# A graph network, LSTM and attention kernel: slots of the mixed stage reordered, the residual summed in TensorE, plain fp32 K and Q

### What is the reference?

```
h = relu(einsum('ts,bsh->bth', adj, x @ Wg0 + bg0))
h = relu(einsum('ts,bsh->bth', adj, h @ Wg1 + bg1))
for p in range(1, 5):
    nw = T // p
    wins = h[:, :nw * p, :].reshape(B * nw, p, H)
    last = lstm_last(Wih[p - 1], Whh[p - 1], bih[p - 1], bhh[p - 1], wins)
    h = h.at[:, arange(nw) * p + (p - 1), :].set(last.reshape(B, nw, H))
x = layernorm(x + h)

q, k, v = split(x @ W)                      # 4 heads of 32
scores = einsum('bhid,bhjd->bhij', q, k) / sqrt(32) + where(adj == 0, -inf, 0)
out = einsum('bhij,bhjd->bhid', softmax(scores), v)
return layernorm(x + out)
```

### Which lines change?

- K and Q are one fp32 matmul each from x1 transposed, and no longer three F32R matmuls; the split halves of x1 transposed and of the weights are gone from VectorE and GpSimd.
- The residual's transposes take the high and low half of the sequence as two F32R matmuls against an F32R identity that accumulate in PSUM, in place of GpSimd's h_sum and one transpose.
- ScalarE copies a group's product out in the slot of that product, and does the exponentials of a slot in that slot or behind the next step's cell activation, in place of one slot later.
- The LSTM state lies in the place of gate O and no longer of gate I.
- K, Q, V and the normalizations stand in other slots; the lead is 8 slots and no longer 10. The variance's epsilon is added on VectorE. x1 has four buffers, and y two.
- The LSTM weights of windows 2 to 4 are transposed at groups 6 to 16 of the graph layers through one bank. Plain steps on lane 0 use banks 0 to 3.
- In the stage of attention alone, TensorE issues scores ahead of weighed values, and VectorE scores ahead of attention.

```diff
-        s.at = GATES_LOW if lane == 1 and len(steps) < len(PLAIN) else GATES_HIGH
+        s.at = GATES_LOW if lane == 0 and len(steps) < len(PLAIN) else GATES_HIGH
-    HEAD = 10
+    HEAD = 8
-        WT_TURN = {2: [0], NG: [1], NG + 1: [2], NG + 2: [3, 4], NG + 3: [5, 6]}
-        WT_BANK = (4, AX, AX, H0, AX, H0, U)
+        WT_TURN = {2: [0], 6: [1], 8: [2], 10: [3], 12: [4], 14: [5], 16: [6]}
+        WT_BANK = (4,) + (GATES_HIGH + GATE_F,) * 6
...
         def _(pool):
...
-                nc.gpsimd.tensor_tensor(var_eps[:, norm], moments[:, norm, :, 1], eps[:], ALU.add).then_inc(eps_made[norm], 1)
-                pool.wait_ge(eps_made[norm], count)
...
-                    nc.gpsimd.tensor_tensor(x1t_lo[:], x1_t[:, g % 2], x1t_hi[:].bitcast(F32),
-                                            ALU.subtract).then_inc(x1t_lo_made, 1)
-                g = at_slot(n, 7)
+                g = at_slot(n, 6)
                 if g is not None:
                     inverse_deviation(0, g + 1)
-                g = at_slot(n, 10)
...
-                    nc.gpsimd.tensor_tensor(graphs_together(h_sum), graphs_apart(seq_hi[:, cols].bitcast(F32)),
-                                            graphs_apart(seq_lo[:, cols].bitcast(F32)), ALU.add).then_inc(hsum_made, 1)
...
         def _(act):
...
                 if gate == GATE_O:
-                    need(act, state_made, s.lane_done)
-                if gate == GATE_I and s.first:
                     need(act, state_lo_made, s.lane_done)
...
             for s in steps[len(PLAIN):]:
-                n = s.slots[0]
-                if n is not None:
-                    group_out(n - 1)
-                    transposed_out(n)
-                tanh_of_cell(s.before)
-                if n is not None:
-                    exponential(n - 1)
-                if not s.first and s.slots[1] is not None:
-                    n = s.slots[1]
-                    group_out(n - 1)
-                    exponential(n - 1)
-                    transposed_out(n)
-                for gate in FIRST_STEP if s.first else LATER_STEP:
-                    activate(s, gate)
+                a, b = s.slots[0], None if s.first else s.slots[1]
+                if a is not None:
+                    transposed_out(a)
+                tanh_of_cell(s.before)
+                if waiting is not None:
+                    exponential(waiting)
+                    waiting = None
+                if s.first:
+                    activate(s, GATE_I)
+                    activate(s, GATE_G)
+                    if a is not None:
+                        group_out(a)
+                    activate(s, GATE_O)
+                    waiting = a
+                else:
+                    if a is not None:
+                        group_out(a)
+                        exponential(a)
+                    if b is not None:
+                        transposed_out(b)
+                    activate(s, GATE_F)
+                    activate(s, GATE_I)
+                    activate(s, GATE_G)
+                    if b is not None:
+                        group_out(b)
+                    activate(s, GATE_O)
+                    waiting = b
...
         def _(pe):
...
-                    product(bank[:, dst], wqk_hi[:, of(1, D)], wqk_lo[:, of(1, D)], x1t_hi[:], x1t_lo[:], True, True,
-                            (x1t_lo_made, g + 1)).then_inc(k_made, 1)
+                    nc.tensor.matmul(bank[:, dst], wqkv[:, of(1, D)], x1_t[:, g % 2], start=True, stop=True).then_inc(k_made, 1)
...
-                        last = nc.tensor.transpose(halves[:, i // 2, of(i % 2)], h_sum[:, of(i)], ident[:])
+                        cols = slice(g * GC + i, (g + 1) * GC, GB)
+                        nc.tensor.matmul(halves[:, i // 2, of(i % 2)], seq_hi[:, cols], ident_r[:], start=True, stop=False)
+                        last = nc.tensor.matmul(halves[:, i // 2, of(i % 2)], seq_lo[:, cols], ident_r[:], start=False, stop=True)
...
                 transposed(n)
+                scores(n)
                 weighed(n)
-                scores(n)
                 group_product(n)
```

More of the change, by code:

```diff
@@ L132, in gnn_lstm_attention @@
         ident = sb("ident", [128, 128])
+        ident_r = sb("ident_r", [128, 128], F32R)
         adj_nat = sb("adj_nat", [T, T])
@@ L174, in gnn_lstm_attention @@
         x_res = part(shared, 0, 2)
-        h_sum = part(shared, 2, 1)[:, 0]
-        k_t = part(shared, 3, 1)[:, 0]
-        x1 = part(shared, 4, 3)
+        k_t = part(shared, 2, 1)[:, 0]
+        x1 = part(shared, 3, 4)
         q_t = part(shared, 7, 2)
@@ L185, in gnn_lstm_attention @@
         attended = part(shared, 25, 1)[:, 0].rearrange("p (n c) -> p n c", c=D)
-        y = part(shared, 26, 3)
-        out_tile = part(shared, 29, 2)
+        y = part(shared, 26, 2)
+        out_tile = part(shared, 28, 2)
         stats = sb("stats", [128, GB, 6])
+        var_eps = sb("var_eps", [128, 2, GB])
+        minus_half = sb("minus_half", [128, GB])
         moments = sb("moments", [128, 2, GB, 2])
-        var_eps = sb("var_eps", [128, 2, GB])
         rstd = sb("rstd", [128, 2, GB])
@@ L218, in gnn_lstm_attention @@
         consts_made = sem("consts_made")
+        ident_r_made = sem("ident_r_made")
         setup_mm = sem("setup_mm")
@@ L253, in gnn_lstm_attention @@
         mom_made = [sem(f"mom_made_{norm}") for norm in "12"]
-        eps_made = [sem(f"eps_made_{norm}") for norm in "12"]
+        var_made = [sem(f"var_made_{norm}") for norm in "12"]
         rstd_made = [sem(f"rstd_made_{norm}") for norm in "12"]
@@ L259, in gnn_lstm_attention @@
         x1t_out = sem("x1t_out")
[L260 to L263, removed]
         k_made = sem("k_made")
@@ L376, in _ @@
             sp.wait_ge(h1_lo, NG)
[L377 to L381, removed]
+            for g in range(-2, NG + 3):
+                if group(g + 2):
+                    need(sp, x1_made, g + 1)
+                    sp.dma_start(by_graph(x_res[:, g % 2]),
+                                 x[(g + 2) * GB:(g + 3) * GB].rearrange("b t d -> t b d")).then_inc(res_in[g % 2], 16)
+                if group(g - 2):
+                    sp.wait_ge(out_made, g - 1)
+                    if g - 2 == NG - 1:
+                        sp.wait_ge(last_out, 1)
+                    sp.dma_start(out[(g - 2) * GB:(g - 1) * GB].rearrange("b t d -> t b d"),
+                                 by_graph(out_tile[:, g % 2])).then_inc(stored[g % 2], 16)
                 if group(g + 1):
@@ L388, in _ @@
                         sp.dma_start(k_exp[rows, (g + 1) % 2, h % 2], k_t[rows]).then_inc(k_spread, 16)
[L389 to L395, removed]
             for n in range(2):
@@ L488, in slot_part @@
                     pool.wait_ge(shift_made[0], g + 1)
-                    need(pool, x1t_made, g - 2)
-                    need(pool, y_made, GB * (g - 2))
+                    need(pool, x1t_made, g - 3)
+                    need(pool, y_made, GB * (g - 3))
                     alone(pool)
-                    normalize(0, x1[:, g % 3], x_res[:, g % 2], x1_made)
-                g = at_slot(n, -10)
+                    normalize(0, x1[:, g % 4], x_res[:, g % 2], x1_made)
+                g = at_slot(n, -8)
                 if g is not None:
                     inverse_deviation(1, g + 1)
-                g = at_slot(n, -12)
-                if g is not None and g < NG - 2:
+                g = at_slot(n, -9)
+                if g is not None:
                     pool.wait_ge(shift_made[1], g + 1)
@@ L589, in group_out @@
                     need(act, v_made, g - 1)
-                    need(act, x1t_lo_made, g - 1)
                     nc.scalar.activation(x1_t[:, g % 2], src, ACT.Copy).then_inc(x1t_out, 1)
-                g = at_slot(n, -1)
+                g = at_slot(n, 3)
+                if g is not None:
+                    act.wait_ge(k_made, g + 1)
+                    need(act, k_spread, 16 * HEADS * g)
+                    nc.scalar.activation(k_t, src, ACT.Copy).then_inc(k_out, 1)
+                g = at_slot(n, 2)
+                if g is not None:
+                    act.wait_ge(q_made, g + 1)
+                    need(act, scores_made, GB * (g - 1))
+                    nc.scalar.activation(q_t[:, g % 2], src, ACT.Copy, scale=HD ** -0.5).then_inc(q_out, 1)
+                g = at_slot(n, 1)
                 if g is not None:
@@ L623, in _ @@
                         tanh_of_cell(s.before)
+            waiting = None
             for s in steps[len(PLAIN):]:
[L625 to L640 removed]
+                a, b = s.slots[0], None if s.first else s.slots[1]
[4 more added lines that the diff above has]
+                    exponential(waiting)
+                    waiting = None
+                if s.first:
[18 more added lines that the diff above has]
+                    waiting = b
+            for n in range(ALONE_FROM, LAST_SLOT):
+                if n > ALONE_FROM:
+                    group_out(n - 1)
```

(127 more changed lines are left out.)

65 lines of the change are left out of this document (11 added, 54 removed).

### Where does the old version spend its time?

How to read it: one execution, slowest core, us unless ns; L and a number is a source line. 1 busy time by engine, 2 the same in 40 slices (tenths; PEclk the granted TensorE clock), 3 DMA queues, 4 the chain that set the end, 5 groups by cost and what they waited for, 6 DMA issues and landing times.

```text
span 580.3 us, 9546 instructions
## 1 busy us (share of the span) xinstructions
PE 512.3 (88%) x3012; PEld 415.2 (72%) x3012; DVE 389.4 (67%) x934; ACT 362.5 (62%) x764; POOL 295.1 (51%) x394
## 2 busy tenths in 40 slices
PE   5999999678998988889988989998798989999982
PEld 4888888556876777667767867777666767777762
DVE  1566568866757778566766675776547688888764
ACT  1677776565756565447665766566456667777761
POOL 1254547743332244645452554755444488878634
PEclk9999999998999999789999999999999999999996
DMA  5411100100000000010010102010102013221121
GB/s 163 147 38 55 37 19 2 37 0 1 0 1 1 2 0 1 19 37 19 20 28 10 37 2 55 1 55 1 55 1 56 10 56 83 73 56 37 37 56 55
DMA packets 33025, 19.77 MB, mean 34 GB/s; under 512 B 1968, under 2 KB 30928, under 8 KB 32976
## 3 DMA queue, kind: packets, MB, share of 16 engines
q1 hardware_dynamic: 32480, 18.82, 11.6%
q10 hardware_dynamic: 496, 0.34, 0.3%
HBM read 10.76 MB, written 4.19 MB: 26 GB/s over the span
## 4 chain that ended last, share of the span: by engine, by line
PE 64%; DVE 13%; ACT 10%; issue 6%; POOL 4%; DMA 2%; SPq 1%; DVEq 0%; ACTq 0%; POOLq 0%
PE bank L856 9%; PE bank L852 9%; PE bank L1047 8%; PE bank L860 8%; PE bank L857 8%; PE bank L1016 6%; ACT lstm L540 5%; PE bank L1029 5%; DVE lstm L679 3%; DVE lstm L691 3%; PE bank L935 3%; PE bank L888 2%; ACT lstm L546 2%; POOL seq_lo L413 2%; PE bank L882 2%
## 5 line engine op out<-in xcount | busy, mean ns | idle before, releaser
L540 ACT ACTIVATE lstm<-bank,gate_bias 128x512 f32<-128x512 f32 (+1 forms) x252 | 146.9, 635 | 72.3 <-PE bank L888 35.0
L856 PE MATMUL bank<-seq_hi,wih_hi 128*128 128x512 f32 (+1 forms) x252 | 101.4, 402 | 10.2 <-ACT lstm L540 5.2
L413 POOL TENSOR_TENSOR seq_lo<-lstm,seq_hi 128x512 fp32r<-128x512 f32 (+1 forms) x36 | 44.4, 1233 | 111.9 <-DVE seq_hi L696 111.9
L413 POOL TENSOR_TENSOR state_lo<-lstm,state_hi 128x512 fp32r<-128x512 f32 (+1 forms) x36 | 41.8, 1161 | 109.9 <-DVE state_hi L696 109.9
L860 PE MATMUL bank<-seq_lo,wih_hi 128*128 128x512 f32 (+1 forms) x252 | 94.1, 374 | 2.3 <-POOL seq_lo L437 2.3
L857 PE MATMUL bank<-seq_hi,wih_lo 128*128 128x512 f32 (+1 forms) x252 | 93.8, 372 | 0.0
L580 ACT ACTIVATE shared<-shared,neg_max 128x128 f32<-128x128 f32 x256 | 81.4, 391 | 13.6 <-DVE neg_max L778 13.4
L691 DVE SCALAR_TENSOR_TENSOR lstm<-lstm 128x512 f32<-128x512 f32 (+1 forms) x72 | 47.8, 663 | 53.0 <-ACT lstm L546 52.9
L679 DVE SCALAR_TENSOR_TENSOR lstm<-lstm 128x512 f32<-128x512 f32 (+1 forms) x72 | 55.2, 767 | 28.1 <-ACT lstm L540 28.0
L1047 PEld LDWEIGHTS bank<-shared 128*128 128x128 f32 x512 | 64.6, 193 | 5.4 <-issue 3.2
L1047 PE MATMUL bank<-shared 128*128 128x64 f32 x512 | 65.8, 272 | 1.8 <-DVE shared L765 1.0
(11 more groups left out here) (92 smaller groups left out, 969.1 us busy)
## 6 DMA issues: line engine op xcount, KB each, us to landing
shared<-in_x SPq DMA_DIRECT2D x32, 256.0 KB, 2.8
shared<-shared SPq DMA_DIRECT2D x64, 64.0 KB, 2.0
out_x<-shared SPq DMA_DIRECT2D x16, 256.0 KB, 2.4
shared<-in_L_gnn_Wih SPq DMA_DIRECT2D x1, 768.0 KB, 4.9
shared<-in_L_gnn_Whh SPq DMA_DIRECT2D x1, 768.0 KB, 6.7
shared<-in_L_gnn_Wih SPq DMA_DIRECT2D x1, 256.0 KB, 3.0
wqkv<-in_L_gnn_W ACTq DMA_DIRECT2D x1, 192.0 KB, 4.5
w<-in_L_gnn_Wg ACTq DMA_DIRECT2D x1, 64.0 KB, 2.2
```

The source lines that it names most:

```text
L413: nc.gpsimd.tensor_tensor(lo, shaped(gates[:, s.lane, GATE_I], s.p), hi.bitcast(F32), ALU.subtract).then_inc(state_lo_made, 1)
L540: nc.scalar.activation(gates[:, s.lane, gate, 0:COLS[s.p]], bank[:, s.at + gate, 0:COLS[s.p]], ACT.Tanh, bias=gate_bias[:, n:n + 1], scale ...
L856: nc.tensor.matmul(dst, hi, x_hi, start=start, stop=False)
```

### How long did it take before?

| | |
|---|---|
| median of 3 runs | 582.16 us |
| profiled execution, own time | 582.04 us |
| its span in the trace | 580.3 us |
| TensorE matmul, busy | 512.3 us (88%) |
| VectorE, busy | 389.4 us (67%) |
| ScalarE, busy | 362.5 us (62%) |
| GpSimd, busy | 295.1 us (51%) |
| TensorE's share of the chain that ended last | 64% |

### Did it help?

The edit hardly moved the run time (-0.45%).

The changed kernel takes 579.46 us, the median of five runs (578.73 to 579.91), against 582.16 us: a ratio of 0.9955, with a 95% interval of 0.994 to 0.9969. It is faster by 2.7 us. The forecast was 571 us, 555 to 587: the direction was right, and the gain of 2.7 us a quarter of the 11 us that were forecast.

What follows compares the result with a forecast made beforehand. The prediction took TensorE to bound the kernel where the change acts. Its terms summed as 582 - 15 - 3 - 3 - 5 + 16 = 572 us, with a fuller clock 571 us, range 555 to 587.

Steps and rivals of the forecast that it cites:

- the order of the copies: Mixed stage: copies out of bank 0 and exponentials follow in their own slot, returning 15 of TensorE's 21 us idle.
- the waits for GpSimd's sum: Residual's transposes: TensorE's 3.1 us of waiting for h_sum goes, counted as 3 us saved.
- the gate banks: First plain LSTM step takes the free banks: 3 of the 5.2 us of products' waits for a gate's activation go.
- K and Q: On TensorE, 32 plain fp32 products take 35 us where 96 split products took 40.0: 5 us saved.
- the residual's products: On TensorE, 128 accumulating products at 0.20 us take 26 us where 64 transposes took 10.2: 16 us more.
- Which engine binds: Between 230 and 330 us, TensorE bounds the kernel, busy 89.5 of 100 us.
- the earlier weights: Earlier LSTM weight preparation only moves work within TensorE's time; no gain was counted.
- a fuller clock: Whole kernel: some fuller granted clock takes the sum from 572 to 571 us.

### Why was the prediction wrong?

The main cause of the small gain: the change took 25.3 us of idle time out of TensorE (68.0 to 42.7 us) and filled most of it with dearer TensorE work. The largest part is the residual's 128 new products, whose stationary operand is every fourth column of the sequence. With 128 neighbouring columns in its place, and nothing else changed, the kernel took 565.45 us in place of 579.46; the strided weight load alone costs 14 to 16 us, of which at least 11 stand at no fuller clock (568.29 us in the run whose granted clock, 0.975, was below the changed kernel's 0.977). The plain fp32 form of K and Q costs another 5 to 6.

The forecast added -15 us for the order of the copies, -3 for the waits for GpSimd's sum, -3 for the gate banks, -5 for K and Q and +16 for the residual's products. Its main failed steps are K and Q, with the wrong sign, and the order, with too large a gain; they put its sum 10 to 11 and 6 to 7 us too low. The residual's products were undersized as well, but so was the wait that they replace, and there the two errors more than cancel.

- **Which engine binds.** The forecast said that TensorE bounds the mixed stage. That held: 16 us taken from TensorE's products by the neighbouring columns showed as 14 to 16 us of time, 11 to 12 at a like clock.
- **The residual's products.** The forecast put 0.20 us on each new product and 0.16 on each old transpose: 16 us more for TensorE. From one start to the next a product takes 0.235 us and a transpose 0.11, so TensorE pays 128 x 0.235 - 64 x 0.11 = 23 us. The term was undersized, since the forecast did not look at how the operand lies in memory: the weight load takes 329 ns at a step of four fp32 elements and 192 ns without the step, and at 329 the load sets the pace. Widening the products to 256 columns changed nothing (579.31 us), so it is not their width.
- **What the old residual cost.** The forecast counted 3.1 us of waits for GpSimd's sum as gained. With the sum back on GpSimd in the changed kernel, TensorE waited 15.9 us for it, and the kernel took 577.4 us, 2 to 3 us less than with the new products. So against that form the residual costs 2 to 3 us in net, where the forecast had 16 - 3 = 13; the intervals of the two overlap, so that may be nothing. It is not quite the old form either: before the change, with a lead of ten slots, TensorE waited 3.1 us for the sum, and the sum with that lead was not tried in the changed kernel. Without the strided load the move to TensorE would be a gain of about 12 us, an estimate from two runs at different clocks (577.4 to 565.45, with the graphs mixed up).
- **K and Q.** This step failed in sign. The forecast compared busy times, 40.0 us for 96 split products with 35 for 32 plain ones. The 35 came out as a sum of busy times (35.2), but neither sum was the time for which TensorE was held: split products of 512 columns last 0.39 us but start 0.23 us apart, so three hold it for 0.69 us, and the plain one holds it for about 0.86, which makes 22 against 28 us. With three F32R products per K and Q put back, low halves left out, the kernel took 574.88 us: the plain form costs TensorE 5 to 6 us where the forecast had 5 us gained. What the splits that it saves on VectorE and GpSimd are worth was not tried.
- **The order on ScalarE.** The forecast took 15 of 21 us back. The mechanism was right, 21.0 us of idle time fell to 2.6, but the term was oversized. With the old order put back alone the kernel took 588.72 us: the idle time ahead of the transposes rose by 14.6 us, TensorE's idle time as a whole by 10.8, and the total by 8 to 9, at a somewhat fuller clock (0.980 to 0.989).
- **Weights and gate banks.** The forecast gave 3 us to the free banks and nothing to the earlier weights. The first matmul on an LSTM state starts 4.3 us earlier, at 115.5 us, while the products' waits for a gate's activation fell from 5.2 to 4.0 us over the span, 1.2 and not 3. Which of the two changes does it was not tried.
- **The clock.** The forecast gave 1 us to a fuller clock. The granted clock rose from 0.95 to 1.00 between 230 and 330 us, but over the whole execution only from 0.976 to 0.978.
- **The last stage.** The stage behind the last gate activation became 4.4 us longer (119.8 to 124.2). It holds 48 of the residual's 128 products, and the longer starts of 48 products make 6.0 us. With the neighbouring columns it took 118.5 us in one execution, so the strided load accounts for most of it: from the last gate activation to the last of the products it is 76.6 us in the changed kernel (453.9 to 530.5) and 71.9 with neighbouring columns (444.6 to 516.5), both at a granted clock of 1.00, and the ends of the two runs differ a little in clock. A second execution with those columns took 123.7 us for the stage, with some 10 us at half the clock.
- **What stays open.** The reordered slots of the last stage, the earlier weights and the lead were not tried one by one.

Put together, from 582.2: order -8 to -9, residual +2 to +3, K and Q +5 to +6, and about -2 for the rest in net give the measured 579.5. The -2 is what is left over and was not measured; the others come from single removals and need not add exactly.

The Trainium skill bears on the load, on its page Advanced Engine Details and Errata, section SBUF Cachelines: lines are of 16 bytes, and at least two hits on a line are needed to hide the access latency. A step of four fp32 elements is 16 bytes, so by that rule every element lies in a line of its own; the trace agrees, with 329 against 192 ns. Only this one step was tried, so no run here shows that the line is the reason.

### What carries over to other kernels?

Price a matmul by the distance between starts in the timeline, not by the busy time of its group: overlapping records of one line or of several are counted more than once, and a comparison of two forms can come out with the wrong sign. Before a transposition moves into a matmul, look at the step of its stationary operand, since a load that goes through memory in steps of four fp32 elements can set the pace of a stream of small products. Idle time that a reorder removes in one place need not be worth its size: here 14.6 us ahead of one group of matmuls were 10.8 us of the engine's whole idle time and 8 to 9 us of the total. Before a few us are put down to a change, compare the granted clocks: here the same matmuls took 5.2 us longer in an execution whose clock had dropped for some 10 us.

### What did the runs show of the hardware?

- A weight load of 128 x 128 F32R takes 192 ns from neighbouring columns and 329 ns from every fourth; products behind such loads start 0.11 and 0.235 us apart. With 256 columns in place of 128 behind the strided load the durations stay (medians of 396 and 397 ns).
- An F32R product of 512 columns from a stream takes 0.23 us of TensorE, and a plain fp32 one, which leaves two records, about 0.86, both in stretches with a granted clock of 1.00.
- In two executions of one kernel, TensorE was busy about half of the same 2 us (1.07 and 1.04). In one the granted clock then fell from 1.00 to 0.50 for some 10 us, in the other it stayed; the stage took 123.7 and 118.5 us.
